# Matrix operands at shifted addresses, and three small reorderings, in a two-batch cross-attention kernel

**Profiler page.** One profiled execution on the slowest core, in us unless ns is written; L12 is line 12 of the kernel. 1 busy time (PEld: TensorE's weight loads), 2 busy tenths in 40 slices (PEclk: granted clock), 3 DMA queues, 4 the chain that ended last, 5 costly groups with the idle time before them and its releaser, 6 DMA issues.

```text
span 124.4 us, 1635 instructions; the slowest of 8 cores (123.1 to 124.4 us)
## 1 busy us (share of the span) xinstructions
PE 116.0 (93%) x557; PEld 97.4 (78%) x557; DVE 90.5 (73%) x155; ACT 82.5 (66%) x170; POOL 44.8 (36%) x47
## 2 busy tenths in 40 slices
PE   6999999999999998999999999999999999999800
PEld 6988888888888886888888978888888888888700
DVE  0528799979599998099998798999743694235860
ACT  5468687999999971679594445695687712915620
POOL 2000000002300000994000039999969302788910
PEclk9999999999999999999999999999999999999996
DMA  3899999996000000027920098200002300033455
GB/s 89 200 281 270 327 287 242 291 397 235 8 0 0 0 0 5 0 49 246 372 92 0 0 60 251 116 0 0 0 0 85 89 0 0 0 84 84 123 136 78
DMA packets 6630, 13.99 MB, mean 112 GB/s; under 512 B 864, under 2 KB 1632, under 8 KB 6368
## 3 DMA queue, kind: packets, MB, share of 16 engines
q1 hardware_dynamic: 6480, 13.78, 39.1%
q10 hardware_dynamic: 144, 0.13, 0.5%
HBM read 11.81 MB, written 2.10 MB: 112 GB/s over the span
## 4 chain that ended last, share of the span: by engine, by line
PE 80%; DVE 12%; POOL 2%; issue 2%; ACT 1%; POOLq 0%; DVEq 0%
PE bank L256 34%; PE bank L283 14%; PE bank L442 12%; PE bank L366 7%; PE bank L459 4%; PE bank L389 3%; PE bank L339 3%; DVE k_raw L828 2%; DVE kT_lo L835 2%; DVE pT_lo L779 2%; DVE wv_lo L915 2%; PE bank L348 1%; DVE q_squares L822 1%; DVE q_raw L806 1%; POOL probs L1107 1%
## 5 line engine op out<-in xcount | busy, mean ns | idle before, releaser
L1069 POOL TENSOR_TENSOR audio_rstd<-audio_var_eps,consts 128x4 f32<-128x4 f32 x2 | 2.9, 1457 | 30.3 <-ACT audio_var_eps L582 30.3
L1069 POOL TENSOR_TENSOR text_rstd<-text_var_eps,consts 128x4 f32<-128x4 f32 x2 | 2.0, 1014 | 31.6 <-ACT text_var_eps L582 31.6
L835 DVE SCALAR_TENSOR_TENSOR qT_lo<-q_raw,cols,qT_hi 128x512 fp32r<-128x512 f32 x8 | 8.8, 1134 | 0.0
L597 ACT ACTIVATE probs<-bank,s_bias 128x512 f32<-128x512 f32 x8 | 5.5, 687 | 4.8 <-DVE s_bias L843 4.7
L779 DVE TENSOR_TENSOR cT_lo<-bank,cT_hi 128x512 fp32r<-128x512 f32 x6 | 4.1, 687 | 5.9 <-ACT cT_hi L539 5.9
L587 ACT ACTIVATE qT_hi<-q_raw,cols 128x512 fp32r<-128x512 f32 x8 | 5.6, 726 | 4.2 <-DVE q_raw L828 4.2
L1074 POOL TENSOR_TENSOR c_lo<-c_in,c_hi 128x384 fp32r<-128x384 f32 x8 | 8.3, 1071 | 0.0
L442 PE MATMUL bank<-wv_hi,cT_hi 128*128 128x512 f32 x21 | 8.3, 394 | 0.0
L442 PE MATMUL bank<-wv_hi,cT_lo 128*128 128x512 f32 x21 | 8.2, 390 | 0.0
L442 PE MATMUL bank<-wv_lo,cT_hi 128*128 128x512 f32 x21 | 8.2, 389 | 0.0
L256 PE MATMUL bank<-pT_hi,c_hi 128*128 128x512 f32 x20 | 7.9, 394 | 0.0
(11 more groups left out here) (179 smaller groups left out, 368.9 us busy)
## 6 DMA issues: line engine op xcount, KB each, us to landing
c_in<-in_ctx_rows SPq DMA_DIRECT2D x2, 768.0 KB, 9.6
y<-in_w_out SPq DMA_DIRECT2D x4, 256.0 KB, 9.0
q_raw<-in_w_text SPq DMA_DIRECT2D x4, 256.0 KB, 10.6
xT_in<-in_x_cols SPq DMA_DIRECT2D x4, 256.0 KB, 11.4
probs<-in_x_cols SPq DMA_DIRECT2D x4, 256.0 KB, 10.9
y<-in_x_rows SPq DMA_DIRECT2D x1, 1024.0 KB, 8.8
xT_in<-in_x_rows SPq DMA_DIRECT2D x1, 1024.0 KB, 10.8
out_rows<-y SPq DMA_DIRECT2D x4, 256.0 KB, 3.2
```

Source lines behind the costliest of these rows:

```text
L597: nc.scalar.activation(probs[:, t, :], scores_bank[b][t][:, :], ACT.Exp, scale=SCALE, bias=s_bias[:, t:t + 1], accum_out=p_sum[:, t:t + 1] ...
L835: nc.vector.scalar_tensor_tensor(out=side.lo[b][c], in0=side.raw[b][c], scalar=cols[:, side.beta, c:c + 1], in1=f(side.hi[b][c]), op0=ALU. ...
```

**Starting point.**

| what | value |
|---|---|
| time, median of 2 (range) | 141.46 us (141.13 to 141.8) |
| the profiled execution's own time | 126.62 us |
| its span, slowest core (all cores) | 124.4 us (123.1 to 124.4) |
| TensorE matmul busy | 116.0 us, 93% |
| VectorE busy | 90.5 us, 73% |
| ScalarE busy | 82.5 us, 66% |
| GpSimd busy | 44.8 us, 36% |
| chain that ended last, by engine | TensorE 80%, VectorE 12%, GpSimd 2%, issue 2%, ScalarE 1% |
| granted TensorE clock, eight cores | 0.987 to 0.997 |

**Task.**

```python
text_p  = x @ W_text + b_text
audio_p = ctx @ W_audio + b_audio
Q, K, V = layer_norm(text_p, g1, beta1), layer_norm(audio_p, g2, beta2), audio_p
alpha   = softmax(Q @ K.T / sqrt(512))
H       = (alpha @ V) @ W_out + b_out
out     = layer_norm(H + x, g_out, beta_out)
```

**Change tried.** Seven pairs of buffers that hold matrix operands get 16 more words, and are used from a start a few bytes into them: xT 8, wv 12, cT and qT 16, kT 20, pT 24, c 48 bytes; wt and wa stay where they were. The sums of the biases move: VectorE takes their partial sums inside the first chunk, TensorE adds them up inside batch 1's first chunk. In the text norm of batch 0 the sum of squares on TensorE comes behind the whole of the second text tile of batch 1, not ahead of its last chunk, and VectorE adds the first audio squares of batch 1 behind the text squares. The variance of the last output tile's rows is made by VectorE, not by ScalarE.

```diff
+        def shifted(name, shape, by):
+            _, a, b = shape
+            whole = sb(name, [P, a * b + 16], f32r)
+            return whole[:, by // 4:by // 4 + a * b].rearrange("p (a b) -> p a b", a=a)
...
-        wv_hi, wv_lo = sb("wv_hi", [P, KD, H], f32r), sb("wv_lo", [P, KD, H], f32r)
+        wv_hi, wv_lo = shifted("wv_hi", [P, KD, H], 12), shifted("wv_lo", [P, KD, H], 12)
...
+        xT_hi, xT_lo = shifted("xT_hi", [P, KH, L], 8), shifted("xT_lo", [P, KH, L], 8)
+        cT_hi, cT_lo = shifted("cT_hi", [P, KD, L], 16), shifted("cT_lo", [P, KD, L], 16)
+        c_hi, c_lo = shifted("c_hi", [P, T, D], 48), shifted("c_lo", [P, T, D], 48)
...
+        qT_hi, qT_lo = shifted("qT_hi", [P, KH, L], 16), shifted("qT_lo", [P, KH, L], 16)
+        kT_hi, kT_lo = shifted("kT_hi", [P, KH, L], 20), shifted("kT_lo", [P, KH, L], 20)
+        pT_hi, pT_lo = shifted("pT_hi", [P, T, L], 24), shifted("pT_lo", [P, T, L], 24)
...
             project_audio(0, 0)
-            project_audio(1, 0, range(KH - 1))
-            project_audio(0, 1, between=biases_summed_first)
+            project_audio(1, 0, range(KH - 1), between=biases_summed_first)
             pe.wait_ge(s_bmean, 1)
             project_audio(1, 0, (KH - 1,))
+            project_audio(0, 1)
...
-            project_text1(1, range(KH - 1))
+            project_text1(1)
             sum_squares(text, 0)
-            project_text1(1, (KH - 1,))
...
-                else:
-                    act.wait_ge(s_yvar_half, 1)
-                    nc.scalar.activation(y_var[:, t:t + 1], y_ssq[:, t + 1:t + 2], ACT.Identity, scale=1.0 / H,
-                                         bias=y_var_half[:, 0:1]).then_inc(s_yvar1, 1)
...
+            def var_last():
+                t = T - 1
+                dve.wait_ge(s_yvar_half, 1)
+                dve.wait_ge(s_yssq_last, 2)
+                nc.vector.tensor_scalar(y_var[:, t:t + 1], y_ssq[:, t + 1:t + 2], 1.0 / H, y_var_half[:, 0:1], ALU.mult,
+                                        ALU.add).then_inc(s_yvar_last, 1)
...
+                    dve.wait_ge(s_cols, DMA)
+                    for i, column in enumerate((BT, BA)):
+                        nc.vector.reduce_sum(b_sums[:, i:i + 1], cols[:, column, :], AX.X).then_inc(s_bsums, 1)
...
-            add_squares(audio, 1, (1,))
             add_biases(text, 0)
             add_squares(text, 0)
-            add_squares(audio, 1, (2, 3))
+            add_squares(audio, 1)
...
             scale_last(1, RIGHT)
+            var_last()
             finish1_whole(2)
```

More of the change, by code:

```diff
@@ L67, in cross_attention @@
         y0 = sb("y0", [P, T, H])
-        xT_hi, xT_lo = sb("xT_hi", [P, KH, L], f32r), sb("xT_lo", [P, KH, L], f32r)
-        cT_hi, cT_lo = sb("cT_hi", [P, KD, L], f32r), sb("cT_lo", [P, KD, L], f32r)
-        c_hi, c_lo = sb("c_hi", [P, T, D], f32r), sb("c_lo", [P, T, D], f32r)
+        xT_hi, xT_lo = shifted("xT_hi", [P, KH, L], 8), shifted("xT_lo", [P, KH, L], 8)
+        cT_hi, cT_lo = shifted("cT_hi", [P, KD, L], 16), shifted("cT_lo", [P, KD, L], 16)
+        c_hi, c_lo = shifted("c_hi", [P, T, D], 48), shifted("c_lo", [P, T, D], 48)
         q_raw, k_raw = sb("q_raw", [P, KH, L]), sb("k_raw", [P, KH, L])
@@ L75, in cross_attention @@
         probs = sb("probs", [P, T, L])
-        qT_hi, qT_lo = sb("qT_hi", [P, KH, L], f32r), sb("qT_lo", [P, KH, L], f32r)
-        kT_hi, kT_lo = sb("kT_hi", [P, KH, L], f32r), sb("kT_lo", [P, KH, L], f32r)
-        pT_hi, pT_lo = sb("pT_hi", [P, T, L], f32r), sb("pT_lo", [P, T, L], f32r)
+        qT_hi, qT_lo = shifted("qT_hi", [P, KH, L], 16), shifted("qT_lo", [P, KH, L], 16)
+        kT_hi, kT_lo = shifted("kT_hi", [P, KH, L], 20), shifted("kT_lo", [P, KH, L], 20)
+        pT_hi, pT_lo = shifted("pT_hi", [P, T, L], 24), shifted("pT_lo", [P, T, L], 24)
         cols = sb("cols", [P, 6, KH])
@@ L190, in cross_attention @@
             sem("last_tile_products"), sem("last_tile_summed"), sem("last_tile_squares_summed"))
-        s_yvar_half, s_yg_last = sem("last_tile_half_var_made"), sem("last_tile_scaled")
+        s_yvar_half, s_yvar_last, s_yg_last = (
+            sem("last_tile_half_var_made"), sem("last_tile_var_made"), sem("last_tile_scaled"))
         s_yn, s_yg, s_yout = sem("y0_normed"), sem("y0_scaled"), sem("y0_finished")
@@ L648, in sum_squares_last @@
                                      accum_out=y_ssq[:, t + n:t + n + 1]).then_inc(s_yssq_last, 1)
-                act.wait_ge(s_yssq_last, n + 1)
                 if n == 0:
+                    act.wait_ge(s_yssq_last, 1)
                     nc.scalar.activation(y_var_half[:, :], y_ssq[:, t:t + 1], ACT.Identity, scale=1.0 / H,
                                          bias=consts[:, EPSILON, 0:1]).then_inc(s_yvar_half, 1)
-                else:
-                    act.wait_ge(s_yvar_half, 1)
-                    nc.scalar.activation(y_var[:, t:t + 1], y_ssq[:, t + 1:t + 2], ACT.Identity, scale=1.0 / H,
-                                         bias=y_var_half[:, 0:1]).then_inc(s_yvar1, 1)
             def rows_to_psum():
@@ L943, in _ @@
             first_audio_lo(0)
[L944 to L947, removed]
             dve.wait_ge(s_btotal, 1)
             nc.vector.tensor_scalar(b_mean[:, :], R[3][:, 0:2], -1.0 / H, None, ALU.mult).then_inc(s_bmean, 1)
+            first_audio_lo(1)
             dve.wait_ge(s_bmean, 1)
@@ L1100, in rstd1 @@
             def rstd1(t):
-                pool.wait_ge(s_yvar1, t + 1)
+                if t < T - 1:
+                    pool.wait_ge(s_yvar1, t + 1)
+                else:
+                    pool.wait_ge(s_yvar_last, 1)
                 nc.gpsimd.tensor_tensor(y_rstd[:, t:t + 1], y_var[:, t:t + 1], consts[:, MINUS_HALF, 0:1],
```

**Predicted.** The prediction took TensorE to bound the kernel where the change acts. Shifts, bias sums and tail at 0 and the reordering at -0.6 us took 141.46 to about 140.8 us; it predicted 140.6 us, range 138.0 to 142.5.

**After the run.** Change in run time: +2.0%.

| what | before | after |
|---|---|---|
| time of the executions that are compared | 126.0 to 127.4 us | 128.7 to 129.5 us |
| ratio after / before, 95% interval | | 1.0198 (1.0138 to 1.0257) |
| profiled execution's own time | 126.62 us | 128.47 us |
| its spans, eight cores (median) | 123.1 to 124.4 us (123.5) | 124.3 to 125.9 us (125.55) |
| start of the last matmul, median of the cores | 117.47 us | 119.33 us |

The change made the kernel slower, by about 2.5 us (1.7 to 3.3 by the interval). In many executions of any of these kernels some cores have a mean granted clock of 0.82 in place of 0.99 and the time is 141 to 143 us (the two of the table before were such), so the ratio compares the other executions, and the experiments set the spans of cores at full clock (a mean granted clock of 0.95 or more) beside those of such cores of the kernel before on the same chip.

What follows compares the result with a forecast made beforehand.

Steps and rivals of the forecast that it cites:

- a fixed cost whatever the columns: Matrix products on TensorE: about 13 ns per product beyond the columns' time, for 512 and 256 columns alike.
- the term put at zero: Shifted operands of the matrix products: can act only on the fixed cost or by one more fetch; likeliest effect zero.
- a cost of where the columns lie would grow with them: Matrix products: an address cost per column would grow with the columns, but 512 and 256 columns show about 13 ns.
- The sentence on the strongest way to a slower kernel: Some 430 products: a start inside a 64-byte piece costs each about 7 ns, giving 143.8 us; over 2% slower 0.12.
- The forecast of -0.6 us: Batch-1 text squares: audio addition put behind, three products ahead, remove TensorE's 0.56 us wait; dense later stages keep it.
- 0, give or take 0.2 us: Tail: variance faster on VectorE, but tile 2's 0.74 us of finishing comes behind it and its store leaves later.

**Why the prediction was wrong.**

**The main cause.** The change moved the operands of the matrix products to other addresses, some by a few bytes and all so that they no longer share one place in 512 bytes. TensorE then needs longer for each product: 229 to 239 ns between the starts of 512-column products in place of 227 to 230, 5.8 ns more on the mean of 435 products, 2.54 us in all. With 0.56 us of idle time gone in exchange, the last matmul starts 1.86 us later. Shown from both sides: with the distances and their padding put alone into the old kernel the median span of cores at full clock (granted clock of 0.95 or more) rose from 123.55 to 125.5 us; with the addresses put back and the reordering kept it was 123.35 us beside 123.75 for the kernel before, and 48 score products took 10.88 us again where the change made it 11.30. Which relation between the addresses decides is not shown.

**The step that failed.** The prediction saw that 227 ns is 13 ns over what 512 columns need at 2.4 GHz, that 256-column products have the same surplus, and concluded that a fixed cost whatever the columns leaves an address little to act on, with zero as the likeliest effect. The surplus was right, the conclusion was not: the term put at zero measured 2.54 us. Its argument that a cost of where the columns lie would grow with them did not hold up either: products of 512 columns became 5.8 ns longer, those of 256 became 2.9 ns shorter (119.6 to 116.7). A constant in a profile in which every operand has the same place says nothing about how it depends on the place. And the place was the same for all: each buffer of these products was a multiple of 512 bytes long, so all started at one place in 512 bytes. That could have been read from the sizes. Nor is the surplus added to every product: on cores whose granted clock was 0.81 the products start 262.6 ns apart, 512 columns at 0.81 of 2.4 GHz with no surplus left, in the kernel with shifted operands and in the one without. So it behaves like a second limit beside the array, hidden when the array is the slower of the two; that this is the fetching of operands is argued, not shown.

**The other side was priced nearly right.** The sentence on the strongest way to a slower kernel gave some 7 ns to each of 430 products, 3.0 us, when 5.8 ns and 2.54 us were measured. Its 7 ns were about half of the surplus, with no row on a shifted operand behind them, so that the size came near is in part luck. It had too low a chance, and half of its mechanism was missing: it named only a start inside a piece of 64 bytes. That does cost (with all shifted operands 20 bytes further on, products stood at 235 to 239 ns), but the 64 bytes of padding that the change puts behind each shifted buffer cost by themselves, with all distances at 0: 231 to 233 ns and a span of 125.0 us. One common move of 64 bytes cost nothing (227 ns, 123.5 us beside 123.6). The diff showed the padding, and the prediction passed over it.

**The reordering.** The forecast of -0.6 us, for the 0.56 us that TensorE idled ahead of the text squares, was right at TensorE at the old addresses, and later stages kept the gain as forecast: with the reordering alone the last matmul starts at 116.94 us in place of 117.47, VectorE's last instruction at 119.75 in place of 120.29 (medians of the cores). In the changed kernel it had less to win. With the addresses moved and the old order kept, the idle time was 0.10 us, since the longer products ahead of it had taken up the rest. And the time shows no gain: with the reordering and all buffers moved by 64 bytes it was 1.004 (0.9986 to 1.0093) of the time before, the median span 123.5 us in place of 123.6.

**The tail.** The prediction put it at 0, give or take 0.2 us, with the store of tile 2 (the last but one of the output) leaving later. Up to VectorE's last instruction that is right: 2.82 us from the last matmul before and 2.86 after. Behind it lies a second miss. That store, of 256 KB, goes out 0.45 us ahead of the start of that instruction, where it was 0.86 us before the change. From that start to the end of the span it took 2.8 to 3.04 us on 9 of the 16 traced cores with the old tail, and 3.31 us or more on 67 of the 72 with the new one. On core 0 of the kernel before, the DMA engines were busy 1.04, 0.39, 0.87 and 0.45 of four half microseconds: tile 2 was nearly through when the last two stores began. On core 0 of the changed kernel it was 1.01, 1.07, 0.96 and 0.12, all in one stretch. By these numbers the new tail costs some 0.3 us, an estimate, and that is most of what the reordering had won. That the later store is the reason is argued: no run has the new tail alone.

**The number.** 140.6 us was counted down from 141.46 us. With every core at full clock, before is 126.6 us and the change lies at 129.1 us, so the forecast of 0.6% less stands against 2% more.

The Trainium skill, "SBUF — State Buffer", section "Operand start alignment", says that an operand must start at a multiple of its element size, and that this is about legality and not speed. The runs here agree as far as they go: every shift was a multiple of the 4 bytes of an element, and what it did was to the speed, 227 to 239 ns a product.

**What to carry to other kernels.**

Padding in one buffer moves the buffers allocated behind it: before changing a size, work out where each matrix operand then starts. The layouts that kept 227 ns here had all streamed and weights operands at one place in 512 bytes, the old one or 64 bytes further on; 20 bytes further on cost 7 to 9 ns a product. Whether one place in 128 or 256 bytes would do was not tried. Compare the distance between the starts of neighbouring products with the columns at the granted clock; a surplus in a stage where no other engine is waited for can grow with the addresses. A cost that is constant in a profile has been shown to be constant only for what varies in that profile.

**What the hardware showed that was not expected.**

**The surplus is gone at a lower granted clock.** Chain rows of a core of the kernel with all shifted operands at 20 bytes, which took 11.32 us for the 48 batch-1 scores on a core at full clock (columns: start us, us, what, how many):

```profile
core 0 of [0, 1, 2, 3, 4, 5, 6, 7], span 140.0 us
...
89.92 4.72 PE bank L444 x18
94.65 12.60 PE bank L258 x48
```

The windows of that core (us, busy time and instructions of each engine, granted clock, DMA share, GB/s) show the clock, 0.81:

```profile
20.00:60.00 40.00, 40.00 (x166) 33.74 (x165) 28.63 (x44) 29.93 (x62) 6.33 (x6) 0.81 0.30 91
60.00:100.00 40.00, 40.00 (x174) 34.00 (x173) 33.38 (x54) 24.16 (x51) 18.98 (x17) 0.81 0.30 88
```

A core of the kernel with the reordering alone, at the old addresses, with the same granted clock:

```profile
core 6 of [0, 1, 2, 3, 4, 5, 6, 7], span 139.0 us
...
94.69 12.60 PE bank L257 x48
```

And one of the kernel with the seven distances but no padding:

```profile
core 0 of [0, 1, 2, 3, 4, 5, 6, 7], span 139.2 us
...
90.19 4.73 PE bank L444 x18
94.92 12.62 PE bank L258 x48
```

The batch-1 scores take 12.60, 12.60 and 12.62 us in the three, 262.6 ns a product, however the operands lie. 512 columns in 262.6 ns are 1.95 columns a ns, 0.81 of 2.4 GHz. At full clock the first two stand at 11.32 and 10.88; the third has no trace there. So what an address costs is hidden once the array takes the columns more slowly. In products of 256 columns a little is left: they start 133.3 to 133.5 ns apart at the lower clock in every kernel, where 131.3 would do. The times agree: the kernel with distances and padding alone, in executions of both in which cores had the lower clock, took 1.0005 (0.9959 to 1.005) of the time before.

**Half-width products went the other way.** The last 18 products, of 256 columns, start 119.6 ns apart before and with all buffers moved by 64 bytes, 116.7 in the changed kernel, 117.2 with padding alone and 122.0 at 20 bytes. 226.7 and 119.6 ns are close to 17 and 9 steps of 13.3 ns, the time of 32 columns at 2.4 GHz; so agreeing operands may make the products fall into step, one step longer than their columns, and disagreeing ones may break the step, which costs some products and favours others. That is argued from the numbers alone.

**Steady and unsteady rhythms.** On the cores, in order of time, in ns between starts: the kernel with the reordering alone goes 236, 228, 233, 230, 227, 227, 226 after a wait and then stays at 226 to 227. The kernel with all at 20 bytes keeps going round 240, 233, 231, 236 in its output products. The first settles, the second does not.

**The neighbours explain little.** In the changed kernel's products by the context and of wv, the mean distance was 233.5 ns while ScalarE alone was busy, 234.1 with VectorE alone, 232.5 with GpSimd alone and 233.8 with all three. The Trainium skill, "SBUF — State Buffer", section "SBUF: two separate sides", says that TensorE never waits for another engine at its port; this trace agrees, with those numbers, as far as means over different products can show it.
